# Making the second causal layer's first rows, queries and keys inside the last two expert units

**Profile.** One profiled execution on the slowest core, in us unless ns is written; L12 is line 12 of the kernel. 1 busy time (PEld: TensorE's weight loads), 2 busy tenths in 40 slices (PEclk: granted clock), 3 DMA queues, 4 the chain that ended last, 5 costly groups with the idle time before them and its releaser, 6 DMA issues.

```text
span 3992.6 us, 56810 instructions
## 1 busy us (share of the span) xinstructions
PE 3415.7 (86%) x21573; PEld 1652.4 (41%) x21574; DVE 2375.3 (59%) x3496; ACT 2091.3 (52%) x4546; POOL 988.4 (25%) x845
## 2 busy tenths in 40 slices
PE   6999999878899999998899888764799888888895
PEld 3444445333434333334334334332344344445674
DVE  5565655656575757575675554333767878785323
ACT  2666665545576666665665554331465455551221
POOL 1241522322202020202111123232434141200574
PEclk8999999979999999999999999776899999998897
DMA  6454536323313030303313134334333232203588
GB/s 187 151 163 124 156 102 203 83 81 88 88 28 95 22 95 22 95 22 88 77 42 84 46 102 115 101 106 103 97 91 114 77 108 58 85 27 121 138 196 227
DMA packets 307098, 399.90 MB, mean 100 GB/s; under 512 B 33677, under 2 KB 271931, under 8 KB 299893
## 3 DMA queue, kind: packets, MB, share of 16 engines
q1 hardware_dynamic: 275718, 341.63, 30.9%
q0 software_dynamic: 26880, 50.49, 5.4%
q10 hardware_dynamic: 4224, 4.19, 0.3%
HBM read 230.48 MB, written 156.17 MB: 97 GB/s over the span
## 4 chain that ended last, share of the span: by engine, by line
PE 60%; DVE 19%; DMA 10%; issue 4%; ACT 3%; SPq 2%; POOL 2%; ACTq 0%; DVEq 0%; another core or an unknown queue 0%; POOLq 0%
PE PSUM L857 15%; PE PSUM L817 12%; DVE M L1086 11%; PE PSUM L835 11%; PE PSUM L748 6%; DMA KS<-mk_d 6%; PE PSUM L879 3%; PE PSUM L794 2%; PE PSUM L656 2%; DVE best L1455 1%; PE PSUM L865 1%; DVE XR L1458 1%; PE PSUM L820 1%; SPq L1610 1%; PE PSUM L838 1%
## 5 line engine op out<-in xcount | busy, mean ns | idle before, releaser
L1086 DVE TENSOR_REDUCE M<-PSUM 128x1 f32<-128x896 f32 (+7 forms) x1702 | 1703.3, 1032 | 994.1 <-PE PSUM L817 565.8
L1023 ACT ACTIVATE P<-PSUM 128x512 f32<-128x512 f32 (+2 forms) x3520 | 1582.2, 502 | 784.5 <-PE PSUM L835 521.0
L817 PE MATMUL PSUM<-KS,QS 99*128 99x512 bf16 (+3 forms) x3592 | 937.2, 343 | 253.1 <-DVE M L1086 89.0
L835 PE MATMUL PSUM<-QS,KS 101*128 101x512 bf16 (+2 forms) x3520 | 1067.7, 341 | 44.1 <-ACT P L1023 15.5
L857 PE MATMUL PSUM<-P,VA 128*17 128x384 f32 (+3 forms) x7040 | 769.0, 516 | 0.0
L835 PEld LDWEIGHTS PSUM<-QS,KS 101*128 101x128 bf16 x3520 | 331.5, 98 | 760.2 <-ACT P L1023 388.9
L817 PEld LDWEIGHTS PSUM<-KS,QS 99*128 99x128 bf16 x3592 | 316.9, 100 | 668.1 <-DVE M L1086 292.6
L748 PE MATMUL PSUM<-XT,W 128*128 128x512 f32 (+2 forms) x656 | 299.7, 585 | 13.0 <-DMA W<-in_L_ffn_wk 12.1
L708 POOL TENSOR_TENSOR QF<-QF,PH 128x1024 f32<-128x1024 f32 (+4 forms) x94 | 154.5, 1644 | 626.1 <-ACT PH L988 585.6
L620 POOL DMA_DIRECT2D QS<-MR x63 | 35.9, 569 | 933.8 <-ACT MR L1015 933.8
L857 PEld LDWEIGHTS PSUM<-P,VA 128*17 128x17 f32 x7040 | 135.0, 96 | 233.0 <-issue 202.3
(11 more groups left out here) (213 smaller groups left out, 3085.7 us busy)
## 6 DMA issues: line engine op xcount, KB each, us to landing
qk_d<-PH SPq DMA_DIRECT2D x120, 256.0 KB
xg_d<-GX SPq DMA_DIRECT2D x19, 1152.0 KB, 12.8
yg_d<-GX SPq DMA_DIRECT2D x17, 1152.0 KB, 8.9
XF<-xg_d SPq DMA_DIRECT2D x17, 1024.0 KB, 7.0
VA<-n_L_ffn_expert_gate_up_w SPq DMA_DIRECT2D x64, 256.0 KB, 5.7
QS<-qk_d SPq DMA_DIRECT2D x36, 384.0 KB, 6.0
KS<-qk_d SPq DMA_DIRECT2D x36, 384.0 KB, 6.1
qk_d<-PH SPq DMA_DIRECT2D x48, 224.0 KB
```

Of the source, the lines that this page charges most:

```text
L817: mm = e.matmul(slot_heads(s, hb)[:, x, a:b], QS[0:KA, g, h + x, 128 * qt:128 * qt + 128], KS[0:KA, g, h + x, a:b], start=True, stop=not d ...
L835: mm = e.matmul(s[:, 0:q1 - q0], KS[0:KB, g, j, 128 * kt:128 * kt + 128], QS[0:KB, g, j, q0:q1], start=True, stop=not diag, skip_group_che ...
L1023: e.activation(P[:, m % NP, 0:q1 - q0], s[:, 0:q1 - q0], ACT.Exp, scale=ly.scale).then_inc(S["act_p"], 1)
L1086: e.tensor_reduce(m[:, qt, h:h + hb], v[:, :, 0:kn], AX.X, ALU.max).then_inc(S["dve_a"], 1)
```

**Timings so far.**

| | before |
|---|---|
| time, median of 3 runs | 4004.94 us (4000.94 to 4005.34) |
| the profiled execution's own time | 3994.29 us |
| its span | 3992.6 us, 56810 instructions |
| TensorE (PE) busy | 3415.7 us, 86% |
| VectorE (DVE) busy | 2375.3 us, 59% |
| ScalarE (ACT) busy | 2091.3 us, 52% |
| GpSimd (POOL) busy | 988.4 us, 25% |
| mean granted TensorE clock | 0.93 of full speed |

**Task.**

```python
# B, T, C, H = 4, 1024, 256, 16;  D = 16;  all float32
x = x + L0_attn(layernorm(x))     # causal, 16 heads, ALiBi bias
x = x + L0_ffn(layernorm(x))      # top-2 of 4 attention experts, see below
x = x + L1_attn(layernorm(x))     # causal, 16 heads, RoPE on q and k
x = x + L1_ffn(layernorm(x))      # shared expert + top-8 of 64 experts

def L0_ffn(x):                    # per batch and expert: attention among its tokens
    for e in range(4):
        order = argsort(~member)              # the expert's tokens, gathered
        q, k, v = xg @ wq[e] + bq[e], xg @ wk[e] + bk[e], xg @ wv[e] + bv[e]
        att = softmax(where(valid, q @ k.T * 0.5, -1e9))
        out[order] += w_tok * ((att @ v) @ wo[e] + bo[e])

def rope(x, pos):                 # L1_attn, on q and k
    r1 = x[0::2] * cos - x[1::2] * sin
    r2 = x[0::2] * sin + x[1::2] * cos
```

**Modification.**

- A new kind of unit, `lead`, for each size: the last unit but one. It loads, gathers, adds and normalises the rows of batch 0 of layer one (index 3 in its tasks) after it has transposed its own successor's rows.
- The last unit transposes and projects those rows at its start, and does swap, rotation, split, store and load of the first half of the queries and keys. Layer one no longer has these tasks.
- The cosine and sine tables are loaded in the last unit (`w3`), and rows of zeros in `KS` in part there.
- The order of the units: batch 0's sizes are raised to the second smallest of the others instead of the smallest, so that neither of the last two units is of batch 0. The key of the last unit but one is raised by 16.
- The tests that pick a program go down from eight tiles for ordinary units and up from one tile for the other kinds; after a `lead` unit they begin at the `final` kinds.
- In layer zero the second halves of the first unit's queries and keys are projected and split earlier (17.1 and 17.5 become 16.2 and 16.45 in the order), and the store of batch 3's rows counts on a semaphore of its own that is awaited in the first unit.

```diff
-    def __init__(self, nt, ahead, first=False, final=False):
+    def __init__(self, nt, ahead, first=False, final=False, lead=False):
...
     def of(self, i):
-        return self.next if i == 2 else self.before if self.first and i == B - 1 else self
+        if i == 2:
+            return self.next
+        if i == 3 and self.lead:
+            return self.after
+        return self.before if self.first and i == B - 1 else self
...
-        self.front = 2 if layer.name == "moe" else 0
+        self.front = 3 if layer.name == "moe" else 0
...
+        if kind == "st" and self.layer.name == "l0" and ix[0] == B - 1:
+            return [("ahead_x1", 16)]
...
+HALF = ("qp", "sw", "ro", "rh", "spl", "qs")
...
-            for g2, x, y in ((0, 15.05, 15.25), (1, 17.1, 17.5)):
+            for g2, x, y in ((0, 15.05, 15.25), (1, 16.2, 16.45)):
...
-        ev = [x for x in ev if not (x[1][1] == 0 and (x[1][0] in FRONT or x[1][0] == "qp" and x[1][3] == 0))]
+        ev = [x for x in ev if not (x[1][1] == 0 and (x[1][0] in FRONT or x[1][0] in HALF and x[1][3] == 0
+                                                      or x[1][0] == "ql" and x[1][3] < 2))]
...
 def next_layer(x):
-    ev = [(-0.4, ("ld", 2)), (x, ("w1", 0)), (17.0, ("s2x", 2)), (17.2, ("ba", 2)), (17.4, ("rs", 2)), (17.5, ("pw", 2))]
+    ev = [(x, ("w1", 0)), (x + 0.05, ("w3", 2))]
+    ev += [(x + 0.1 + 0.8 * k, ("xt", 2, k // 2, k % 2)) for k in range(4)]
+    ev += [(x + 3.5 + 1.5 * k, ("qp", 2, k // 2, 0, k % 2)) for k in range(4)]
+    for w in range(2):
+        y = x + 7.0 + 9.0 * w
+        ev += [(y, ("sw", 2, w, 0)), (y + 4.0, ("ro", 2, w, 0)), (y + 8.0, ("rh", 2, w, 0)),
+               (y + 8.5, ("spl", 2, w, 0)), (y + 15.0, ("qs", 2, w, 0))]
+    ev += [(36.0 + 1.5 * k, ("vp", 2, k // 2, k % 2)) for k in range(4)]
+    return ev
+
+
+def lead_rows(x):
+
+    ev = [(x, ("ld", 3)), (x + 17.0, ("s2x", 3)), (x + 17.2, ("ba", 3)), (x + 17.4, ("rs", 3)), (x + 17.5, ("pw", 3))]
     for k in range(NT):
-        ev += [(0.5 + 1.3 * k, ("gx", 2, k)), (4.0 + 1.5 * k, ("x2", 2, k)), (4.2 + 1.5 * k, ("bs", 2, k)),
-               (19.0 + 0.35 * k, ("nm", 2, k))]
-    ev += [(25.0 + 0.8 * k, ("xt", 2, k // 2, k % 2)) for k in range(4)]
-    ev += [(29.0 + 1.5 * k, ("qp", 2, k // 2, 0, k % 2)) for k in range(4)]
-    ev += [(36.0 + 1.5 * k, ("vp", 2, k // 2, k % 2)) for k in range(4)]
+        ev += [(x + 0.5 + 1.3 * k, ("gx", 3, k)), (x + 4.0 + 1.5 * k, ("x2", 3, k)), (x + 4.2 + 1.5 * k, ("bs", 3, k)),
+               (x + 19.0 + 0.35 * k, ("nm", 3, k))]
     return ev
...
     if layer.final:
         ev += next_layer(0.4 * len(layer.pairs()) + 0.1)
+        ev.append((max(over[1], 32.0) + 0.3, ("kz", 2, 0)))
+        ev += [(max(over[g], 32.0) + 0.1 * w + 0.4, ("ql", 2, w, g)) for g in range(2) for w in range(2)]
...
-        ev.append((x + 3.0, ("nr", 3)))
+        if layer.lead:
+            ev += lead_rows(x + 3.0)
+        else:
+            ev.append((x + 3.0, ("nr", 3)))
...
-            e.tensor_reduce(least, count[:, E0:B * E0], AX.X, ALU.min).then_inc(x, 1)
+            e.tensor_scalar(below, count[:, E0:B * E0], -1.0, None, ALU.mult).then_inc(x, 1)
             e.wait_ge(x, before + 3)
+            e.max(few, below).then_inc(x, 1)
+            e.wait_ge(x, before + 4)
+            e.tensor_scalar(least, few[:, 1:2], -1.0, None, ALU.mult).then_inc(x, 1)
...
+            e.tensor_scalar(keyf[:, n - 1:n], keyf[:, n - 1:n], float(2 * NT), None, ALU.add).then_inc(x, 1)
...
-                    e.dma_start(COS[:, :], d["c_cos"]).then_inc(S["w1_rest"], 16)
-                    e.dma_start(SIN[:, :], d["c_sin"]).then_inc(S["w1_rest"], 16)
-                    e.dma_start(KS[96:99, :, :, :].rearrange("p g h n -> p (g h n)"), d["c_zero"]).then_inc(
-                        S["w1_rest"], 16)
+                    e.dma_start(KS[96:99, 2:4, :, :].rearrange("p g h n -> p (g h n)"),
+                                d["c_zero"][:, 0:8 * T]).then_inc(S["w1_rest"], 16)
...
+                elif kind == "w3":
+                    e.dma_start(COS[:, :], d["c_cos"]).then_inc(S["w1_turn"], 16)
+                    e.dma_start(SIN[:, :], d["c_sin"]).then_inc(S["w1_turn"], 16)
...
+        units.update({3 * NT + nt: unit_order(Unit(nt, nt, lead=True)) for nt in range(1, NT + 1)})
...
-            kinds = [group * NT + nt for group in (1, 2, 0) for nt in range(NT, 0, -1)]
+            kinds = [NT + nt for nt in range(NT, 0, -1)]
+            kinds += [group * NT + nt for group in (3, 2, 0) for nt in range(1, NT + 1)]
...
-                    if k > 2 * NT:
+                    if 2 * NT < k <= 3 * NT:
                         e.br(label + "end").branch_hint(hint)
+                    elif k > 3 * NT:
+                        e.br(label + f"test{2 * NT + 1}").branch_hint(hint)
```

More of the change, by code:

```diff
@@ L37 @@
             + ["sh_rows", "sh_weights", "first_weights"] + [f"sh_res{b}" for b in range(B)])
-DMA_SEMS += ["w1_qkv", "w1_rest"]
+DMA_SEMS += ["w1_qkv", "w1_rest", "w1_turn"]
 DMA_SEMS += ["mask0", "unit_counts", "unit_count", "unit_masks", "unit_zero", "first_iota"]
@@ L42 @@
              "add0", "add1", "fin", "out_st"] + [f"ye{x}_in{k}" for x in range(2) for k in range(2 * B)]
-AHEAD_SEMS = ["ahead_ld0", "ahead_ld1", "ahead_st0", "ahead_st1", "ahead_rows", "ahead_wv", "ahead_y"]
+AHEAD_SEMS = ["ahead_x1", "ahead_ld0", "ahead_ld1", "ahead_st0", "ahead_st1", "ahead_rows", "ahead_wv", "ahead_y"]
 FIRST_SEMS = ["first_rows", "first_ident", "first_qk", "first_vo", "first_rest"]
@@ L104 @@
 class Unit(Layer):
-    def __init__(self, nt, ahead, first=False, final=False):
+    def __init__(self, nt, ahead, first=False, final=False, lead=False):
         Layer.__init__(self, "moe", 1, nt, False, 0.5)
         self.next = Layer("l1", B, NT, True, 0.25) if final else Layer("moe", 1, ahead, False, 0.5)
-        self.first, self.final = first, final
+        self.first, self.final, self.lead = first, final, lead
         self.before = Layer("l0", B, NT, True, 0.25)
+        self.after = Layer("l1", B, NT, True, 0.25)
     def of(self, i):
-        return self.next if i == 2 else self.before if self.first and i == B - 1 else self
+        if i == 2:
[3 more added lines that the diff above has]
+        return self.before if self.first and i == B - 1 else self
 PE_ACT = ("xt", "qp", "vp", "mt", "yt", "xu", "tr", "gt")
@@ L687, in normalise_y @@
             name = O.normal("cn", i, t)[0]
-            w.wait_ge("x1_out", "st", i)
+            if O.layer.name == "moe":
+                w.carried("ahead_x1", 16)
+            else:
+                w.wait_ge("x1_out", "st", i)
             w.wait_ge("pool_x", "cw", i)
@@ L699, in split @@
             done = O.at(name, *task)
-            if O.layer.name == "l1":
+            if O.layer.of(i).name == "l1":
                 w.wait_ge("act_x", "rh", i, wi, g2)
@@ L1102, in attention_dve @@
                     _, _, wi, g2 = task
-                    w.wait_ge("w1_rest", "w2", 0)
+                    if moe:
+                        w.wait_ge("w1_turn", "w3", i)
                     w.wait_ge(f"swap{wi}", "sw", i, wi, g2)
@@ L1268, in attention_dve @@
                 elif kind == "bk":
-                    order_units(e, w, O.at("dve_x", *task) - 18)
+                    order_units(e, w, O.at("dve_x", *task) - 21)
             if l0:
@@ L1281, in order_units @@
             upi = sm[0:1, 6, 0:n].bitcast(I32)
-            least = sm[0:1, 7, 0:1]
+            least, below, few = sm[0:1, 7, 0:1], sm[0:1, 8, 0:(B - 1) * E0], sm[0:1, 9, 0:8]
             w.wait_ge("dve_x", "rc", B - 1, NR0 - 1)
@@ L1287, in order_units @@
             e.wait_ge(x, before + 2)
-            e.tensor_reduce(least, count[:, E0:B * E0], AX.X, ALU.min).then_inc(x, 1)
+            e.tensor_scalar(below, count[:, E0:B * E0], -1.0, None, ALU.mult).then_inc(x, 1)
             e.wait_ge(x, before + 3)
+            e.max(few, below).then_inc(x, 1)
+            e.wait_ge(x, before + 4)
+            e.tensor_scalar(least, few[:, 1:2], -1.0, None, ALU.mult).then_inc(x, 1)
+            e.wait_ge(x, before + 5)
             e.tensor_scalar(count[:, 1:E0], count[:, 1:E0], least, None, ALU.max).then_inc(x, 1)
-            e.wait_ge(x, before + 4)
+            e.wait_ge(x, before + 6)
             e.tensor_tensor(score, count[:, later], sequencef[:, later], ALU.subtract).then_inc(x, 1)
+            before += 2
             e.wait_ge(x, before + 5)
@@ L1312, in order_units @@
             e.tensor_scalar(keyf[:, n:n + 1], keyf[:, n:n + 1], float(NT), None, ALU.add).then_inc(x, 1)
-            e.wait_ge(x, before + 16)
+            e.tensor_scalar(keyf[:, n - 1:n], keyf[:, n - 1:n], float(2 * NT), None, ALU.add).then_inc(x, 1)
+            e.wait_ge(x, before + 17)
             e.tensor_copy(key[:, 1:], keyf[:, 1:]).then_inc(x, 1)
@@ L1540, in attention_sp @@
                 if kind == "ld":
-                    w.wait_ge("pe_a", "xt", i - 1, 1, 1)
```

(9 more changed lines are left out.)

**Effect.** Run time went down by 0.62%.

The changed kernel takes 3980.4 us (median of 3 runs, 3973.66 to 3982.31) against 4004.94 us. The ratio is 0.9938, with a 95% interval from 0.9915 to 0.9960: 24.5 us less, where about 42 were forecast. In one experiment two of ten executions took 5611.6 and 17808.2 us where the other eight took 3999.5 to 4011.4 us, and times and ratios here are of executions without such a slowdown.

The account below looks back on a forecast made before the run. The prediction took the kernel around the change to be bound by waits, not by TensorE. Its terms, 36 - 6 + 12 = 42 us less, gave 3962 us, between 3935 and 3986, with 0.91 for faster.

Parts of the forecast that it names:

- The last unit and the gap: Last expert unit to layer one's first scores: new chain puts them near 2752 instead of 2787.6, 36 us less.
- the unit's own work would fit below the chain: Last expert unit: its own work should fit below the chain that ends at first scores near 2752.
- the step that failed: Last unit but one: gathers and VectorE work go into partly idle engines; program-order waits and new code cost 6 us.
- Layer zero's end: End of layer zero: projecting the coming unit's second halves earlier leaves perhaps 12 us less of TensorE's 20.6 us idle.
- The sum: Whole kernel: 36 - 6 + 12 = 42 us less, giving 3962 us.
- The forecast's way to the other side: Last two units: gathers stretch the first by 33 us, only 25 us come back, about 4013 us; slower given 0.05.

**Why the prediction was right in direction and range, and where its sum missed.**

The forecast was 3962 us (3935 to 3986) from three terms: 36 us saved in the last expert unit and the gap behind it, 6 us lost in the last unit but one, 12 us saved at layer zero's end. Measured were 3980.4 us, 24.5 us less than before instead of 42.

**The main cause of the gain is in two places, and the rows' move takes part of it back.** At layer zero's end, the earlier second halves and the store that is not waited for, put alone into the kernel before, took it from 4006.1 to 3992.2 us, a ratio of 0.9962 (0.9948 to 0.9975). With the rows also made one unit earlier, but the swap, rotation, split, store and load of layer one's first queries and keys (the chain) left in layer one, the kernel took 4005.5 us, a ratio of 0.9990 (0.9973 to 1.0007): some 11 us are lost again. With the chain run beside the last unit's work as well, which is the whole change, the ratio is 0.9938: some 21 us come back, and the intervals of these two ratios do not overlap. They leave both sizes open by about 10 us. What the chain's move does is seen in TensorE's wait ahead of layer one's first scores: 50.4 us before, 52.6 us with only the rows moved, 18.6 us with the whole change.

**The last unit and the gap: right, but for the last leg.** The forecast started the new chain at the last unit's start and added up weights, projections, both rotations and splits, stores and reloads to first scores near 2752 us, 87 us after the store that ends the unit before (2664.56 us). The keys landed 83.9 us after that store. Then 7.0 us went by that had no term: the unit's end and three loads issued behind it, for which the first scores wait. No run took that wait out. From the store to the first scores the traces have 123.0 us before and 91.0 us after, 32 us less where 36 were forecast. That the unit's own work would fit below the chain was right: TensorE had ended it 18.6 us ahead of the first scores.

**The last unit but one: the step that failed.** It was forecast to lose 6 us to layer one's rows and to new code, and it lost 16.3 us (49.4 to 65.7). The added work was judged rightly: VectorE's busy time rose from 14.3 to 29.1 us and GpSimd's from 14.0 to 32.1. The forecast set it against the idle time of these engines, and put waits in program order and new code at 6 us together without working either out. VectorE does its tasks in order, and TensorE waited for row maxima that stood behind the adds and normalisations for 16.5 us instead of 4.0; 1.4 us more went into the unit's start, where a program is entered that had not run. With none of the rows' tasks in it the unit took 45.8 us, and TensorE waited 4.3 us for the maxima. With 12 of the 16 gathers left out it took 61.8 us, and with the normalisations behind the last maxima 62.4 us. So twelve gathers are some 4 us of it and that one place at most 3 us. How the rest divides between the adds' own time and their place wasn't tried by itself.

**Layer zero's end: right in size, in part by luck.** The forecast was 12 us for the earlier projections and splits of the coming unit's second halves. Measured were 14 us (10 to 21), but for these and for the store together. That the store is no longer waited for (8.9 us on the chain before) was no term of the forecast. The whole change with only the old places kept took 3989.9 us, a ratio of 0.9955 (0.9933 to 0.9978) against 0.9938 (0.9915 to 0.9960), so the places are worth some 7 us, with intervals that overlap. TensorE's wait ahead of the first unit's first scores was 20.6 us before, 18.5 us with the store alone freed, and 7.7 us behind one of 3.2 us with both. The wait that the forecast named did shrink; how the 14 us divide between the two is not settled.

The single pair of traces hid this gain: the first unit's first scores came at 816.4 us before, 817.1 us after, and 817.6 us in the kernel with that part alone, which was yet 14 us faster by its times. The profiled execution of the kernel before took 3994.3 us, while 31 later executions of the same kernel took 3995.3 to 4019.8. It had been quick in layer zero: batch 2's bias addition came at 616.4 us, and at 620.7 to 623.9 us in three kernels that change that layer only at its end. From that addition to the first unit's first scores it was 200.0 us before and 194.3 us with the part alone; where the rest of the 14 us lies, the traces don't show.

**The sum.** Layer zero's part alone has a ratio of 0.9962 and the whole change 0.9938. By their quotient the units' part gives about 10 us (0.24%); the intervals overlap, so it is known only to about ten microseconds either way. The last two units and the gap behind them gave 15.8 us between the profiles of before and after (172.5 to 156.7), but in the kernel with layer zero's part alone, whose unit programs are the ones of before, they were 165.3 us, at a granted clock of 0.81 in the last unit but one instead of 0.71; against these the changed kernel's 156.7 us are 8.6 us less. The forecast had 30 us here. Of the 20 us missed, the last unit but one is 10 and the last leg before the first scores, less what the chain ran faster, is 4; the rest is within what the clock and the intervals leave open.

The forecast's way to the other side, in which the gathers stretch the last unit but one by all the 33 us of their work and idle time, did not come: leaving twelve of sixteen out gave 3.9 us back. Its 4013 us also left out the 12 us of layer zero's end that the forecast counted; with them it would be 4001 us.

**What to carry to other kernels.**

Idle time of an engine is no room for work by itself. Before tasks are moved into a stage, look at which of that engine's later tasks the bottleneck engine waits for, and count what the moved ones put ahead of them, their own waits included. A step that only makes room can lose by itself (here the rows' move, about 6 us by the traces and 11 us by the times), and is judged with what it makes room for. When a chain has been moved, look again at which wait ends last: here it was no longer the keys but a load of weights that the first scores do not read. A stage boundary's place in one trace moves by several microseconds from one execution to the next: for a gain under 0.5% run the part alone, timed beside the kernel it changes.

**What the runs showed of the hardware that had not been expected.**

- Entering a unit program for the first time took SyncE 4.5 us from the closing store to the first load in the last unit but one, and 5.9 us in the last, 4.2 us of them one piece of issue. In the changed kernel nine of the fifteen steps from unit to unit took 1.1 to 1.2 us, and the six where, by the units' lengths and places, the size or kind of unit changes took 1.8, 2.0, 7.3, 5.0, 4.5 and 5.9 us.
- At layer zero's end the wait for the store's landing (8.9 us) was removed, and the issue time ahead of the first scores rose from 3.7 us to 5.3 in the changed kernel, 7.5 in the one with the old places and 6.4 in the one with layer zero's part alone: a part of that gain was taken back there. Why it rose is open.
- The same 188 matmuls of the last unit but one were busy for 36.9 us at a granted clock of 0.69, 31.7 us at 0.81 and 30.5 us at 0.86. This spread is as large as the terms that were to be told apart.
